# A graph network's late passes: one pair of edge groups in ten through a built matrix, and fp32 column numbers for VectorE's one-hots

## The diff under test

The pairs that go through the built matrix become every 10th instead of every 12th: 10 of 104 pairs instead of 8, 100 units per pass instead of 80. The units now stand at every position of a stretch of ten. A tile's destination range in the matrix is 11 columns wide instead of 12, so codes and their products are 440 columns wide instead of 480, and the products of L1299 have 176 instead of 192. The column numbers against which VectorE compares are fp32 instead of fp16 (L1222) and bf16 (L1218); what it writes stays bf16.

```diff
-PERIOD = 12
+PERIOD = 10
 D_PAIRS = range(PERIOD, PAIRS, PERIOD)
 G_PAIRS = [h for h in range(PAIRS) if h not in D_PAIRS]
-TW = 12
+TW = 11
 D_COLS = len(D_PAIRS) * PU
...
-UNIT_AT = {PERIOD * (k // (2 * RANGES)) + (0, 1, 2, 3, 4, 6, 7, 8, 9, 10)[k % (2 * RANGES)]: k for k in range(D_UNITS + 1)}
+UNIT_AT = {PERIOD * (k // (2 * RANGES)) + k % (2 * RANGES): k for k in range(D_UNITS + 1)}
...
-        late_iota = src_hi[:, CODE:2 * CODE].bitcast(FP16)
-        d_code = src_hi[:, 2 * CODE:2 * CODE + D_COLS]
+        late_iota = src_hi[:, CODE:3 * CODE]
+        d_code = src_hi[:, 3 * CODE:3 * CODE + D_COLS]
...
-        d_sum = more[:, :].rearrange("p (o c) -> p o c", o=2)
+        d_sum = more[:, 0:2 * U * CW].rearrange("p (o c) -> p o c", o=2)
...
-                        dve.tensor_scalar(late_lo[:, n // RANGES % 2, u * PIECES + i, :], iota_b[:, :],
+                        dve.tensor_scalar(late_lo[:, n // RANGES % 2, u * PIECES + i, :], iota[:, :],
                                           d_lo[:, first + u:first + u + 1], d_w[i][:, first + u:first + u + 1],
                                           ALU.is_equal, ALU.mult)
```

## The program it belongs to

```python
def _rgcn_conv(x, src, dst, edge_type, edge_weight, W, root, bias):
    xj = x[src]
    m = jnp.zeros((xj.shape[0], W.shape[2]), dtype=x.dtype)
    for r in range(W.shape[0]):                       # 4 relations
        mask = (edge_type == r).astype(x.dtype)[:, None]
        m = m + mask * (xj @ W[r])
    m = m * edge_weight[:, None]
    out = jax.ops.segment_sum(m, dst, num_segments=x.shape[0])
    return out + x @ root + bias
...
h = jax.nn.relu(_rgcn_conv(x, src, dst, edge_type, ew, W1, root1, b1))
h = _rgcn_conv(h, src, dst, edge_type, ew, W2, root2, b2)
x = _layernorm(x + h, axis=-1)
```

## The kernel as it stood

| | before |
|---|---|
| time, median of 3 runs | 4149.52 us (4145.72 to 4154.48) |
| the profiled execution's own time | 4152.77 us |
| its span in the profile | 4150.9 us |
| PE busy | 3597.3 us (87%) |
| PEld (weight loads) busy | 2869.4 us (69%) |
| DVE busy | 2191.1 us (53%) |
| ACT busy | 1736.1 us (42%) |
| POOL busy | 2911.5 us (70%) |
| chain that ended last, by engine | POOL 33%; issue 11%; PE 2%; DMA 1% |

### Profiler output for the unedited kernel

One profiled execution on the slowest core, in us unless ns is written; L12 is line 12 of the kernel. 1 busy time (PEld: TensorE's weight loads), 2 busy tenths in 40 slices (PEclk: granted clock), 3 DMA queues, 4 the chain that ended last, 5 costly groups with the idle time before them and its releaser, 6 DMA issues. The chain is left out here.

```text
span 4150.9 us, 69255 instructions
## 1 busy us (share of the span) xinstructions
PE 3597.3 (87%) x23726; PEld 2869.4 (69%) x23726; DVE 2191.1 (53%) x7678; ACT 1736.1 (42%) x4653; POOL 2911.5 (70%) x3027
## 2 busy tenths in 40 slices
PE   5999999999989999799988888888876888888884
PEld 4888888888866777566656666666664666666664
DVE  6888888888872222533343444444422444444441
ACT  1444444444441111311125555555554444454452
POOL 4777777777617776377737777777775777777776
PEclk8999999999999999799978998999986888888895
DMA  6766767677647776577742222222222222222222
GB/s 203 214 211 211 214 212 213 208 219 212 199 112 211 199 200 183 142 224 219 220 120 58 68 68 63 68 68 63 68 68 52 57 55 57 55 57 56 55 57 52
DMA packets 410114, 549.05 MB, mean 132 GB/s; under 512 B 66033, under 2 KB 286961, under 8 KB 409489
## 3 DMA queue, kind: packets, MB, share of 16 engines
q0 software_dynamic: 110016, 254.08, 23.1%
q1 hardware_dynamic: 277184, 264.23, 21.1%
q10 hardware_dynamic: 22546, 26.14, 1.9%
HBM read 441.65 MB, written 102.55 MB: 131 GB/s over the span
## 5 line engine op out<-in xcount | busy, mean ns | idle before, releaser
L576 POOL DMA_INDIRECT work<-table_rel,reli x1536 | 1470.7, 957 | 534.9 <-issue 462.0
L576 POOL DMA_INDIRECT work<-table_pre,srci x832 | 806.3, 969 | 270.7 <-issue 268.6
L1270 PE MATMUL bank<-work 128*128 128x72 f32 x3072 | 470.9, 319 | 300.0 <-DMA work<-table_rel,reli 299.5
L1270 PEld LDWEIGHTS bank<-work 128*128 128x128 f32 x3072 | 454.8, 232 | 357.1 <-DMA work<-table_rel,reli 347.6
L2101 ACT ACTIVATE work<-iota,local 128x72 f32<-128x72 f32 x1536 | 396.7, 342 | 477.3 <-PE bank L1270 477.2
L2106 ACT ACTIVATE work<-work,ew,src_lo 128x72 f32<-128x72 f32 x1536 | 540.1, 434 | 6.4
L1289 PE MATMUL bank<-work,late_lo 128*128 128x480 bf16 x1680 | 424.5, 389 | 53.2 <-DVE w_both L1178 27.6
L1113 PE MATMUL bank<-work,acc 128*128 128x360 f16 x2574 | 438.7, 317 | 31.2 <-DVE acc L1366 18.0
L815 PE MATMUL bank<-w_both,work 128*128 128x256 f32 x1664 | 442.3, 392 | 19.3 <-DVE work L780 10.2
L576 POOL DMA_INDIRECT work<-table_mean,srci x312 | 303.9, 974 | 170.9 <-issue 88.1
L827 PEld LDWEIGHTS bank<-work 128*128 128x128 f32 x3328 | 400.6, 195 | 5.9 <-ACT work L914 1.0
(11 more groups left out here) (312 smaller groups left out, 5277.4 us busy)
## 6 DMA issues: line engine op xcount, KB each, us to landing
work<-adj SPq DMA_DIRECT2D x104, 720.0 KB
adj<-X SPq DMA_DIRECT2D x130, 450.0 KB
work<-ea_cols SPq DMA_DIRECT2D x208, 256.0 KB, 2.9
work<-adj SPq DMA_DIRECT2D x52, 810.0 KB
work<-table_rel,reli POOLq DMA_INDIRECT x1536
work<-table_pre,srci POOLq DMA_INDIRECT x832
table_rel<-work ACTq DMA_DIRECT2D x25, 512.0 KB
table_rel<-work SPq DMA_DIRECT2D x25, 512.0 KB, 2.9
```

Of the source, the lines that this page charges most:

```text
L576: pool.indirect_dma_start(into[:, u, :], None, tables[p], bass.IndirectOffsetOnAxis(ap=idx_of(p)[:, t:t + 1].bitcast(U32), axis=0)).then_i ...
L1270: mm = pe.matmul(bank[4 + m % LATE_BANKS][:, 0:PAIR_WIN], late_gat[n % LATE][:, u, :], late_hot[:, n % LATE_HOTS, u * PAIR_WIN:(u + 1) * P ...
```

## Forecast, written ahead of the run

The prediction took GpSimd's gathers to bound passes 3 and 4. It summed 4149.5 - 40 (gathers) - 10 (fp32 inputs) + 5 (TensorE lag) = 4104.5 us, predicting 4105 us, range 4086 to 4126.

## Measured

New time over old: 1.0014, so close to no change.

| | before | after |
|---|---|---|
| time, median of 40 runs each | 4152.02 us (4144.35 to 4157.86) | 4157.53 us (4148.1 to 4164.54) |
| ratio after / before | | 1.0014, 95% interval 1.0009 to 1.0019 |
| span of the profiled execution | 4150.9 us | 4152.5 us |

A forecast was written before the change was run, and what follows sets the result against it.

The forecast's parts named there:

- The bound: Passes 3 and 4: GpSimd, issuing one gather after another, sets the time; VectorE, ScalarE and TensorE follow.
- -40 us for 32 gathers: Passes 3 and 4: two pairs per pass move to the built matrix, taking 32 gathers of about 1.25 us off the path.
- -10 us from the fp32 inputs: Gathers beside VectorE's 16-bit one-hots and codes: fp32 input ends half of some 20 us of stretching, -10 us.
- +5 us for TensorE's lag: Allowance of +5 us for TensorE lagging at the matrix pairs and at the ends of the passes.
- The way named for the slower side: TensorE at mean clock waits for longer one-hots: 95 us per ten pairs instead of 90, about 4,205 us; slower 0.08.

## Afterwards

### Why the prediction was wrong

**The main cause.** In passes 3 and 4 VectorE compares rows of column numbers with the code of each edge (L1222, 440 columns; called codes). Made from fp32 column numbers in SBUF, these codes stretched GpSimd's gathers, which take 944 ns at the median. GpSimd's chain of gathers sets the end of both passes, so every stretch counts. The sum of gather time above 944 ns, called the loss, went from 20.7 to 67.5 us; these 46.8 us took back all of the 39.8 us that 32 fewer gathers saved. With 16-bit column numbers, and one pair in ten kept, the kernel took 4116.85 us where the kernel before took 4153.18 and the change 4157.53. That the gain and the loss nearly cancelled is chance.

**The bound: right.** The prediction said that GpSimd's gathers set the time of passes 3 and 4. In the trace after they are still 0.30 us apart, and GpSimd waited 3.1 us for TensorE in both passes together, against 5.5 us before.

**-40 us for 32 gathers: right.** The prediction took 32 gathers of about 1.25 us off the path. With 16-bit inputs the ten-pair kernel, that is the one that sends one pair in ten through the built matrix, was 36.3 us faster than before while its loss was 5.1 us larger (25.8 against 20.7), which leaves about 41 us for the gathers.

**-10 us from the fp32 inputs: wrong, and this step failed.** The prediction had seen a gather of 1.81 us beside codes and VectorE's one-hots of 128 columns (L1218), both with 16-bit input, and reckoned that an fp32 input would end half of a loss of 20 us. It took the narrow type for the cause, with no row of an fp32 instruction of that size beside a gather. It also let VectorE's longer instructions cost nothing, because they run beside TensorE's products; they ran beside the gathers as well. The runs show the reverse: on the kernel before, fp32 inputs alone cost 35.4 us (4188.57 against 4153.18) and raised the loss to 60.1 us. In the ten-pair kernel they cost 41.7 us of loss (67.5 against 25.8 with 16-bit inputs). Nearly all is the codes': with them alone back in fp16 the time was 4121.41 us. So the term was about +42 us, not -10. The other 5 us of the 46.8 are there with 16-bit inputs too (25.8 against 20.7) and go with 200 units of work on the matrix instead of 160; no term stood for them. With these two in the place of -10, and the +5 us for TensorE that was not seen left out, the sum is 4149.5 - 40 + 42 + 5 = 4156.5 us, near the measured 4157.53.

**+5 us for TensorE's lag: not seen.** The prediction allowed for TensorE falling behind, as no position in the order of the pairs was now without a unit of work on the matrix. TensorE was busy 687 of 800 us in a stretch of pass 4 (660 before) at a granted clock of 0.92 (0.87 before), and GpSimd waited less for it, not more. The way named for the slower side, TensorE and VectorE setting a period of 95 us for ten pairs, did not occur: the loss was GpSimd's own, inside the instructions that issue gathers.

**What the hold is.** With the same fp32 numbers read from PSUM in pass 4 alone, the loss of that pass fell from 34.8 to 2.4 us, pass 3 kept 31.9, and the time fell to 4124.21 us, though the codes took 665 instead of 449 ns. VectorE's copies out of PSUM agree: in the trace after, 543 gathers overlapped those alone and none took over 1.0 us. One operand in SBUF is not enough for a hold: 45 gathers overlapped only additions of a PSUM operand to one in SBUF (L1173), and again none took over 1.0 us. The ends of the stretched gathers show that they wait for the codes: during 192 of the 201 a code ended, and each of the 192 ended some 0.12, 0.46 or 0.82 us behind the end of a code (110, 37 and 45 of them). So it is something that GpSimd needs and that VectorE's codes keep when their column numbers lie in SBUF.

The Trainium skill names such a thing: by its page "SBUF — State Buffer", section "Who interferes with whom", a VectorE instruction in a mode that uses two ports holds the port pair that it shares with GpSimd for the whole instruction, and GpSimd is blocked meanwhile. By the Trainium skill's page "VectorE: DVE Perf Modes", section "What auto-detection actually checks", such a mode needs a single source and the destination in SBUF, and gives the 4x mode when every tensor is also 16-bit with a step of 1, and the 2x mode otherwise. For the codes the trace agrees: PSUM input left 2.4 us of loss in a pass, 16-bit input 25.8 us in two passes, fp32 input 67.5 us. For the one-hots it agrees less: they too have source and destination in SBUF, and of the gathers that overlapped them alone 0 of 52 (16-bit) and 8 of 60 (fp32) took over 1.0 us. An estimate from the clock of 0.96 GHz on that page of the Trainium skill, with two and four columns a cycle, gives a code of 440 columns 115 ns more in fp32 than in 16 bits; the traces have 449 - 343 = 106 ns. The port itself is not in the trace; what the runs show is that the place of the input switches the hold on and off, and that fp32 lengthens it.

**Left open.** Reading the column numbers from PSUM in both passes was not tried, nor were 16-bit numbers in PSUM. Why a row of one-hots holds a gather so much more rarely than codes do is not shown.

### What to carry to other kernels

Where GpSimd's indirect DMAs set the pace, subtract the count times the median from their busy time, and see which instructions of VectorE lie beside the stretched ones; a mean 1.4% above the median (957 against 944 ns, before) was worth 20.7 us here, one 4.8% above it (989, after) 67.5 us. Before one changes the type or the place of an operand on another engine, ask what it does to that engine's hold on the gathers: codes that took 665 ns but read PSUM cost GpSimd almost nothing, codes of 449 ns from SBUF cost it over 30 us a pass. And when two changes come in one, time each alone: here one gave 36 us and the other took 41.

### What was not expected of the hardware

The loss does not grow in step with VectorE's instruction. From 16-bit to fp32 input a code grew from 343 to 449 ns, by 31%, but of the gathers that overlapped codes alone 20 of 142 were above 1.0 us with 16-bit input and 122 of 145 with fp32 (counted from the traces of the two ten-pair kernels). One-hots of 128 columns alone, even twelve in a row, stretched 0 of 52 gathers in 16 bits and 8 of 60 in fp32, none of these beyond 1.10 us. The longest gathers, up to 2.41 us in the trace after, stood where codes followed a row of one-hots directly: the 28 stretched gathers that met both made 32.6 of its 67.5 us of loss.
